# Product halves of 512 columns and a direct block of 152, with alternating matmuls

**Profiler page.** How to read it: one execution, slowest core, us unless ns; L and a number is a source line. 1 busy time by engine, 2 the same in 40 slices (tenths; PEclk the granted TensorE clock), 3 DMA queues, 4 the chain that set the end, 5 groups by cost and what they waited for, 6 DMA issues and landing times.

```text
span 347.4 us, 5817 instructions
## 1 busy us (share of the span) xinstructions
PE 342.5 (99%) x1941; PEld 314.6 (91%) x1941; DVE 248.7 (72%) x638; ACT 101.3 (29%) x234; POOL 18.1 (5%) x37
## 2 busy tenths in 40 slices
PE   8999999999999999999999999999999999999996
PEld 7999999999999999998899899899899899889985
DVE  4772399976286799678688777867857957868743
ACT  5661452322222750431212313204123023121200
POOL 3000000010003000101001001001001000100000
PEclk9999999999999999999999999999999999999999
DMA  7961311111010165463054045026116306305103
GB/s 215 346 231 60 86 40 60 62 68 39 22 60 2 60 162 192 146 249 122 26 208 161 0 181 215 0 104 234 57 32 242 121 26 248 122 24 192 53 0 121
DMA packets 17327, 39.87 MB, mean 115 GB/s; under 512 B 2595, under 2 KB 8995, under 8 KB 17316
## 3 DMA queue, kind: packets, MB, share of 16 engines
q1 hardware_dynamic: 17172, 39.66, 32.7%
q10 hardware_dynamic: 144, 0.07, 0.1%
HBM read 29.92 MB, written 10.63 MB: 117 GB/s over the span
## 4 chain that ended last, share of the span: by engine, by line
PE 98%; DVE 1%; issue 0%
PE ps L888 40%; PE ps L841 22%; PE ps L878 13%; PE ps L829 11%; PE ps L904 7%; PE ps L898 3%; PE ps L810 1%; PE ps L924 1%; DVE o_sb L797 0%; PE ps L855 0%; PE ps L912 0%; DVE warm L584 0%
## 5 line engine op out<-in xcount | busy, mean ns | idle before, releaser
L841 PE MATMUL ps<-wf,wc_hl 128*128 128x460 f32 (+1 forms) x432 | 76.4, 338 | 0.0
L841 PEld LDWEIGHTS ps<-wf,wc_hl 128*128 128x128 f32 x432 | 70.2, 188 | 5.9
L888 PE MATMUL ps<-g_pair,xs 128*128 128x460 f32 x288 | 67.2, 372 | 0.0
L888 PEld LDWEIGHTS ps<-g_pair,xs 128*128 128x128 f32 x288 | 52.4, 188 | 5.5
L878 PE MATMUL ps<-gd,xs 128*128 128x256 f32 x384 | 47.8, 282 | 0.0
L878 PEld LDWEIGHTS ps<-gd,xs 128*128 128x128 f32 x384 | 47.2, 188 | 0.3
L888 PE MATMUL ps<-g_pair,xs_s 128*128 128x460 f32 x192 | 44.9, 371 | 0.0
L797 DVE TENSOR_TENSOR o_sb<-ps,o_sb 128x460 f32<-128x460 f32 (+1 forms) x48 | 23.8, 514 | 22.2 <-PE ps L904 21.8
L829 PE MATMUL ps<-wf,wc_hl 128*128 128x460 f32 (+1 forms) x216 | 38.9, 343 | 0.0
L888 PEld LDWEIGHTS ps<-g_pair,xs_s 128*128 128x128 f32 x192 | 35.5, 188 | 3.8
L829 PEld LDWEIGHTS ps<-wf,wc_hl 128*128 128x128 f32 x216 | 35.8, 193 | 3.3 <-ACT wf L284 0.3
(11 more groups left out here) (90 smaller groups left out, 327.6 us busy)
## 6 DMA issues: line engine op xcount, KB each, us to landing
x_raw<-xT SPq DMA_DIRECT2D x16, 512.0 KB, 3.4
o_sb<-xr SPq DMA_DIRECT2D x16, 512.0 KB, 3.9
out<-o_sb SPq DMA_DIRECT2D x14, 512.0 KB, 2.7
wf_raw<-wf SPq DMA_DIRECT2D x6, 580.0 KB, 6.2
wc_raw<-wc SPq DMA_DIRECT2D x5, 512.0 KB, 3.3
c_st<-p_dram SPq DMA_DIRECT2D x21, 72.5 KB, 2.2
p_dram<-p_hl SPq DMA_DIRECT2D x2, 580.0 KB, 9.1
wf_raw<-wc SPq DMA_DIRECT2D x8, 128.0 KB, 3.5
```

What stands on the lines that cost most here:

```text
L841: ins = pe.matmul(ps[NB * odd + b][:, 0:width(b)], wc_hl[odd][:, a, k * P:(k + 1) * P], wfb[b][:, m, k, :], start=(k == 0 and i == 0), sto ...
L888: ins = pe.matmul(half_sums(bank), tokens(kind, a)[:, j * P:(j + 1) * P], operand(weight, j, m), start=(start and j == 0 and n == 0), stop ...
```

**Starting point.**

| what | value |
| --- | --- |
| median of 3 runs | 349.11 us (348.9 to 349.62) |
| profiled execution: its time | 349.22 us |
| profiled execution: span | 347.4 us |
| TensorE matmuls busy | 342.5 us (99%), 1941 instructions |
| TensorE weight loads busy | 314.6 us (91%), 1941 instructions |
| VectorE busy | 248.7 us (72%) |
| ScalarE busy | 101.3 us (29%) |
| mean granted TensorE clock | 1.0 |

**Computes.**

```python
def cond(x, weight, bias, A, B, scale, adapter_id):          # adapter_id: one per sequence
    base = einsum('bsi,oi->bso', x, weight) + bias
    low = einsum('bsi,bri->bsr', x, A[adapter_id])
    return base + scale[adapter_id][:, None, None] * einsum('bsr,bor->bso', low, B[adapter_id])

def ffn(h):
    weights, selected = top_k(einsum('bsd,ed->bse', h, gate_w), 2)
    w_full = sum(one_hot(selected, 8) * softmax(weights)[..., None], axis=2)
    lora = einsum('ebsr,eor,bse->bso', einsum('bsd,erd->ebsr', h, lora_A), lora_B, w_full)
    return einsum('bsd,od->bso', h, base_w) + base_b + 2.0 * lora

x + ffn(cond(x, ...))
```

**Patch.** The halves become 512 columns wide, so the direct block holds 136 columns (152 with the adapter's 16). A direct matmul now stands before each product matmul of the first four products; in stage A, two column blocks alternate inside one loop over k. The expert matmuls become 12 of 512 columns. The order of the products and the order of the token sums change, S1 gets a buffer of its own, two of the sums are formed at the end of the batch before, and the raw differences of weights stand in the buffers of their low parts. VectorE adds 4 final pieces of 512 columns instead of 6 pieces.

```diff
-HALF = 460
+HALF = 512
 DIRECT = W - 2 * HALF
 BLOCKS = [(0, DIRECT), (DIRECT, DIRECT + HALF), (DIRECT + HALF, W)]
 GD = R + DIRECT
-OUTS = [(0, DIRECT - EG), (DIRECT - EG, DIRECT - EG + HALF), (DIRECT - EG + HALF, D)]
+OUTS = [(0, HALF), (HALF, D)]
...
-A11, A12, A21, A22, S2, S3, S4 = range(7)
-S1 = A21
+A11, A12, A21, A22, S3, S1, S2, S4 = range(8)
...
-FINALS = 6
+FINALS = 4
...
         def t_buffer(kind, j):
-            return t_raw[:, j // 3, kind - T1, :]
+            if j >= 2:
+                return t_late[:, j - 2, kind - T1, :]
+            return t_raw[j][:, kind, LO, :]
...
             def row_tile(n, odd, blocks, after_block=None):
                 pe.wait_ge(s_clo, n - EARLY + 1)
-                for q, b in enumerate(blocks):
-                    pe.wait_ge(s_free, NB * n + q - 2 * NB + 1)
+                pe.wait_ge(s_free, NB * n - 2 * NB + 2)
+                for group in (blocks[:2], blocks[2:]):
+                    if len(group) == 1:
+                        pe.wait_ge(s_free, NB * n - 2 * NB + 3)
                     for k in range(KT):
                         for i, (a, m) in enumerate(PASSES):
-                            ins = pe.matmul(ps[NB * odd + b][:, 0:width(b)], wc_hl[odd][:, a, k * P:(k + 1) * P], wfb[b][:, m, k, :],
-                                            start=(k == 0 and i == 0), stop=(k == KT - 1 and i == 2))
-                    ins.then_inc(s_blk, 1)
+                            for b in group:
+                                ins = pe.matmul(ps[NB * odd + b][:, 0:width(b)], wc_hl[odd][:, a, k * P:(k + 1) * P],
+                                                wfb[b][:, m, k, :], start=(k == 0 and i == 0), stop=(k == KT - 1 and i == 2))
+                                if k == KT - 1 and i == 2:
+                                    ins.then_inc(s_blk, 1)
...
-            def direct(b, h, kinds, between=()):
...
-            def product(bank, kind, weight, start, between=()):
+            def product(bank, kind, weight, start, between=(), beside=None):
                 for j in range(HT):
                     for n, (a, m) in enumerate(PASSES):
+                        if beside:
+                            h, half, x = beside
+                            ins = pe.matmul(direct_sums(h), tokens(x, a)[:, j * P:(j + 1) * P], gd[:, m, HT * half + j, :],
+                                            start=(half == 0 and j == 0 and n == 0), stop=False, skip_group_check=True)
+                            if half and j == HT - 1 and n == 2:
+                                ins.then_inc(s_first, 1)
                         ins = pe.matmul(half_sums(bank), tokens(kind, a)[:, j * P:(j + 1) * P], operand(weight, j, m),
                                         start=(start and j == 0 and n == 0), stop=False, skip_group_check=True)
...
-            def expert_products(h, pieces):
+            def expert_products(h, piece, bank):
                 for n, (a, m) in enumerate(PASSES):
-                    for piece, sums in pieces:
-                        ins = pe.matmul(sums, lw_hl[:, h, a, :], lbf_hl[:, m, slice(*OUTS[piece])], start=False,
-                                        stop=(n == 2), skip_group_check=True)
-                        if n == 2:
-                            ins.then_inc(s_out, 1)
+                    ins = pe.matmul(half_sums(bank), lw_hl[:, h, a, :], lbf_hl[:, m, slice(*OUTS[piece])], start=False,
+                                    stop=(n == 2), skip_group_check=True)
+                ins.then_inc(s_out, 1)
...
-                direct(b, 0, (A11, A12)).then_inc(s_first, 1)
...
-                product(BANK_A, A11, B11, True,
-                        between=[(0, lambda: direct_stack_product(0)), (2, lambda: transpose_stack(1))])
+                product(BANK_A, A11, B11, True, beside=(0, 0, A11))
...
+                product(BANK_C, S3, T3, True, beside=(0, 1, A12))
...
+                product(BANK_B, S2, T2, True, beside=(1, 0, A21),
+                        between=[(1, lambda: transpose_stack(0)), (3, lambda: direct_stack_product(0))])
...
+                product(BANK_D, S1, T1, True, beside=(1, 1, A22))
```

More of the change, by code:

```diff
@@ L72 @@
 STAGE_A = NB * MT
-FINALS = 6
+FINALS = 4
 SUMS = 4
+ACCS = 6
 XPARTS = 8
@@ L127, in adaln_ffn @@
         warm = shared("warm", [P, 512], F32R)
+        t_raw = [shared("t_raw0", [P, 7, 2, HALF], F32)]
         g_pair = [sb("g_pair0", [P, 7, 2, HALF], F32R)]
         wf_raw = shared("wf_raw", [P, RAW_SLOTS, W + NSPLIT], F32)
+        t_raw.append(shared("t_raw1", [P, 7, 2, HALF], F32))
         g_pair.append(sb("g_pair1", [P, 7, 2, HALF], F32R))
@@ L133, in adaln_ffn @@
         g_pair.append(sb("g_pair3", [P, 3, 2, HALF], F32R))
+        t_late = shared("t_late", [P, 2, 4, HALF], F32)
+        g_late_lo = sb("g_late_lo", [P, 2, 4, HALF], F32R)
         wfb = [None, shared("wf1", [P, 2, KT, HALF], F32R)]
-        g_late = sb("g_late", [P, 2, 4, 2, HALF], F32R)
+        g_late_hi = sb("g_late_hi", [P, 2, 4, HALF], F32R)
+        lbf_hl = shared("lbf_hl", [P, 2, D], F32R)
+        p_hl = sb("p_hl", [P, 2, W], F32R)
+        bias_hi = sb("bias_hi", [P, W], F32R)
+        u1 = sb("u1", [P, HALF], F32)
+        sb("pad1", [P, 2 * KT * HALF - 2 * 4 * HALF - 3 * W - HALF], F32)
         wfb.append(shared("wf2", [P, 2, KT, HALF], F32R))
-        xs_s = sb("xs_s", [P, 3, 2, HT * P], F32R)
+        xs_s = sb("xs_s", [P, 4, 2, HT * P], F32R)
         o_sb = sb("o_sb", [P, 2, D], F32)
@@ L202, in adaln_ffn @@
         s_cfree = sem("c_used")
+        s_czero = sem("c_rows_cleared")
         s_bzero = sem("bias_sums_cleared")
@@ L375, in _ @@
                     load_residual(TPB * b + TPB + h, h)
-            for n, (h, piece) in enumerate([(h, piece) for h in range(2) for piece in range(NB)]):
+            for n, (h, piece) in enumerate([(h, piece) for h in range(2) for piece in range(2)]):
                 lo, hi = OUTS[piece]
@@ L424, in _ @@
             pool.tensor_tensor(bias_lo[:], bsum[:], as_f32(bias_hi[:]), ALU.subtract).then_inc(s_bparts, 1)
+            pool.wait_ge(s_bparts, 2)
+            pool.memset(as_f32(c_st[LC_ROWS // 32 * 32:ONE_ROWS[0], :]), 0.0).then_inc(s_czero, 1)
             for b in range(1, B):
@@ L518, in _ @@
                 bias_high(b)
-            for kind in (T2, T3, T1, T4):
+            for kind in (T3, T2):
                 for j in (2, 3):
@@ L548, in batch @@
             def batch(b, first=False, last=False):
-                token_stack_high(b, 0)
-                sum_high(b, S3, raw_s3, 2)
+                if first:
+                    sum_high(b, S3, raw_s3, 1)
+                    sum_high(b, S1, raw_s1, 2)
                 sum_high(b, S2, raw_s2, 3)
[L552 to L557, removed]
                 act.wait_ge(s_prod, PRODS * b + 1)
                 act.activation(u1[:], half_sums(BANK_A), ACT.Copy).then_inc(s_u1, 1)
-                gate_exp(b, 0)
+                sum_high(b, S4, raw_s4, 4)
+                if first:
+                    for kind in (T1, T4):
+                        for j in (2, 3):
+                            difference_high(kind, j)
+                token_stack_high(b, 0)
+                stack_copy(b, 0)
+                if not last:
+                    act.wait_ge(s_x[0], 16 * b + 32)
+                    x_quadrant_high(A11, raw_a11)
+                gate_exp(b, 0)
+                if not last:
+                    act.wait_ge(s_x[1], 16 * b + 32)
+                    act.wait_ge(s_prod, PRODS * b + 3)
+                    x_quadrant_high(A21, raw_a21)
+                token_stack_high(b, 1)
+                weighted_high(b, 0)
+                stack_copy(b, 1)
+                if not last:
+                    act.wait_ge(s_prod, PRODS * b + 5)
+                    x_quadrant_high(A12, raw_a12)
                 gate_exp(b, 1)
-                weighted_high(b, 0)
+                if not last:
+                    act.wait_ge(s_prod, PRODS * b + 6)
+                    x_quadrant_high(A22, raw_a22)
                 weighted_high(b, 1)
@@ L565, in batch @@
                     act.wait_ge(s_lbr, 16)
+                    act.wait_ge(s_pst, 32)
+                    act.wait_ge(s_c, 16 * len(STACK_P))
                     split_high(act, lbf_hl[:, HI, :], lbf_raw[:]).then_inc(s_lbh, 1)
                 if not last:
[L568 to L576, removed]
+                    sum_high(b + 1, S3, raw_s3, 1)
+                    sum_high(b + 1, S1, raw_s1, 2)
             batch(0, first=True)
@@ L686, in bias_low, with late_differences, form_s3, form_s1 @@
                           c_st[row, lo:hi]).then_inc(s_blo, 1)
-            x_low(0, 0, *QUADRANTS[0])
-            x_low(0, 1, *QUADRANTS[1])
+            def late_differences(first, kinds):
+                for i, kind in enumerate(kinds):
+                    for j in (2, 3):
+                        difference_low(kind, j, first + 2 * i + j - 2)
+            def form_s3(b):
```

(163 more changed lines are left out.)

42 lines of the change are left out of this document (16 added, 26 removed).

**Effect.**

| | before | after |
| --- | --- | --- |
| median | 349.15 us (348.9 to 349.62, 6 runs) | 384.97 us (381.78 to 385.63, 6 runs) |
| profiled execution: span | 347.4 us | 383.8 us |
| mean granted TensorE clock of the profiled execution | 1.0 | 0.982 |

A forecast was written before the change was run, and what follows sets the result against it. TensorE was taken to bound the kernel end to end, its matmuls being 98% of the chain. The sum 349.1 + 9.5 (stage A) + 9.1 (eight batches) was given as about 367.5 us; the prediction was 367, between 355 and 371.

The forecast's parts named there:

- this floor: Narrow matmuls: each costs near 0.108 us, the time in which the next weights load; a wide neighbour does not hide it.
- A wide matmul: Stage A and product matmuls: at 0.44 ns a column, 512 columns take about 0.232 us, 0.023 more than 460.
- Stage A: Stage A: pays 9.9 us for 432 wide matmuls, gets back only 0.4 from 216 narrow ones.
- A batch: Each batch: pays 1.9 us for products and 0.1 for stack products, saves 0.4 at experts, 0.5 at direct block; 1.1 net.
- VectorE's new order: VectorE's order of work: seems to keep ahead of TensorE and adds little; no size of its own was given.
- alternation hiding the loads: Strongest way to be faster: 152 columns take 0.073 us, stage A level, a batch saves 0.6, near 345 us; faster overall 0.2.

**Why the prediction was right in its direction and wrong in its size.**

The prediction said 367 us, between 355 and 371 (its terms add up to 367.7, where it wrote 367.5); 384.97 was measured. Its direction and its mechanism of the matmuls' cost held. What it left out is the waits at the seams, where one part of the kernel passes into the next.

**The main cause is the pitch of the matmuls (the time that each adds to the end), about 20 of the 36 us.** Every matmul loads its own weights, and the load of the next begins when the present one starts. A matmul too short to cover that load costs 0.11 us however narrow it is. So the cut of the direct block from 256 to 152 columns gave back little (0.119 to 0.111 us each), and the halves grown from 460 to 512 columns paid in full. The prediction put this floor at 0.108 us, and that a wide neighbour would not hide it. In the changed kernel a pair of narrow and wide took 0.342 us, 0.231 of it the wide one's. With only 104 of 152 columns in the narrow matmuls a batch took 29.27 us, with the narrow ones all ahead of the wide ones 29.10, unaltered 29.21; with the wide one's stationary operand cut to 64 of 128 columns, so that its load is shorter, 27.61. There the narrow matmul took 0.07 us and the wide one as long as before. The Trainium skill, in "TensorE: Matmul & The Clock Gate", section "LDWEIGHTS (loading the stationary operand)", gives the load as its columns divided by 1.2, in ns: an estimate by that page is 107 ns for 128 columns and 53 for 64. The trace agrees by the spacing: 0.108 us a narrow matmul where 12 of them stand together, and 0.07 us behind which a load of 64 columns begins, which is no longer the load's time but what 152 columns take by the line of the wider ones (0.073, an estimate from the pitches of 256 and 460). The recorded length of a load of 128 columns, 0.19 us, is longer than either.

**The sizes of these terms were right.** A wide matmul was said to cost 0.023 us more: it cost 0.022 (0.231 against 0.209). Stage A, the product of the two layers' weights, was said to pay 9.5 us net: its pitch cost 9.2. A batch was said to pay 1.1 us net: it paid 1.3. Stage A and eight batches are 9.2 + 1.3 + 9.3 = 19.8 us of pitch, against 18.6 predicted.

**The failed step: that VectorE's new order "seems to keep ahead of TensorE and adds little", by which every wait was put at nothing.** The prediction gave no row for it, and left the order of GpSimd, ScalarE and the DMA queue out. The waits at these seams, and the lower clock behind them, are the other 16.6 us:

- *At the end of stage A, 7.2 us.* Two blocks of the last row tile now alternate, so they end together, and the buffer for the rounded bias moved from the place of the direct block's weights to that of the second block's. GpSimd therefore starts when both are done, and TensorE stands 4.1 us for its two steps of 1.16 and 2.64 us. The six bias matmuls and the 24 wide ones behind them then ran partly at 1.2 GHz and took 3.1 us more. With that block done first and VectorE forming the low part, the kernel took 377.08 us instead of 384.97.
- *In the first batch, 7.7 us beyond its pitch.* The second batch's tokens are loaded behind two stores to DRAM that took 9.3 us to land. The kernel before had the same order of transfers, but ScalarE split those tokens as the last thing in its batch and waited 0.4 us for them; now the first split stands ahead of the gate's exponential. ScalarE waited 8.3 us for the load, TensorE 3.5 us for the token stack, the clock fell to 1.2 GHz (granted 0.50 between 160 and 165 us), and a wait of 1.1 us for the expert operand followed; what is left of the 7.7 us was not measured apart. With the stores issued behind the loads the 3.5 us wait was gone, and the first batch took 31.1 us instead of 37.2.
- *At the first row tile that takes over used banks, 1.7 us.* Two alternating blocks need both their banks (the buffers that hold TensorE's sums) free before the first matmul, where each used to wait for its own; VectorE forms two weight differences of 0.60 us each before it frees the second one. With both repairs above and the row tiles no longer alternating, the wait was gone, and 371.16 us were measured instead of 374.2 (four runs each, and the two groups overlap).

The two repairs together gave 10.8 us where 15 were expected of them, and which part of that belongs to the clock in each run is open: the runs of a kernel spread by up to 4 us. What is left at 371.16, 21.6 us above the kernel before, is the 19.8 us of pitch and a first batch that still takes 31.1 us where the later ones take 29.2; the 1.1 us wait for the expert operand in it was not tried by itself.

The way by which the time could have ended lower, alternation hiding the loads, had been priced at 345 us. No run showed it: a pair took 0.342 us alternating and 0.341 apart.

**What to carry to other kernels.**

Ask of every matmul whether it is longer than the load of the next one's weights; narrowing it below that (here from 256 columns at 0.119 us to 152 at 0.111) saves next to nothing, and a long neighbour does not lend its spare time. Before columns are moved from narrow to wide matmuls, price both ends by pitch.

When the main loop's order changes, follow each in-order engine through the seams (last tile to first batch, first batch to second) and not only through the steady state: waits at three places that the steady batches do not have cost 16.6 us here, part of it by the clock that fell behind them.

**What the runs showed of the hardware.**

- The order of the weight loads showed no more than one load ahead: in the alternating stretch the load of the wide matmul starts with the narrow one (both at 206.25 us) although TensorE had been in a wide matmul for 0.24 us before. The Trainium skill, in "TensorE: Matmul & The Clock Gate", section "Architectural detail: the array is 16× 32×32, not 1× 128×128", says that the queue can pull weight loads ahead of matmuls in flight; here it pulls one, and a second one to bridge a short matmul was not seen.
- A stationary operand of 64 columns in the narrow matmul changes nothing (29.14 us a batch), in the wide one it saves 1.6 us: the load that counts is the one that runs during the short matmul.
- The same wait of 1.7 us was followed by a granted clock of 0.68 over 4 us in one execution (the kernel with both repairs), and by 1.00 in another (the changed kernel, 48 to 124 us). The price of a short wait can differ from run to run.
